# Half of an item's token products moved behind the next item's slice logits

## The edit

In every step but the last, the product of the second half of the features (`token_half(1, ...)`) is taken out of its place behind the turned maxima and in front of the next queries. It now runs in the following step, behind that step's logits and in front of the norms. `sum_psum` counts there. The last step still runs both halves together.

```diff
+                    def token_half(c, u, L=L, last=False):
+
+                        return pe.matmul(bank[bSum + c][:, :], y[:, u, c * 128:(c + 1) * 128], L, start=False, stop=last,
+                                         skip_group_check=True)
+
                     def tokens(n, u, L=L, last=False):
 
-                        for c in range(DC):
-                            mm = pe.matmul(bank[bSum + c][:, :], y[:, u, c * 128:(c + 1) * 128], L, start=False, stop=last,
-                                           skip_group_check=True)
-                        mm.then_inc(sum_psum, 1)
+                        token_half(0, u, L, last)
+                        token_half(1, u, L, last).then_inc(sum_psum, 1)
...
-                    def step(i, j, k, ahead, final=False):
+                    def step(i, j, k, ahead, final=False, first=False):
                         u, n, odd = j % U, 2 * k + j // U, j % 2
                         v, w, nv = (u + 1) % U, (u + 2) % U, n + 1 if u == U - 1 else n
                         spread(i)
                         logits(i)
+                        if not first:
+                            token_half(1, (u - 1) % U).then_inc(sum_psum, 1)
                         norms(i + 1)
                         if ahead:
                             turn(i + 1, v)
...
                             logits(i + 1, bF2, yT2)
                             tokens(i, u)
                             return
-                        tokens(i, u)
+                        token_half(0, u)
                         if ahead:
                             queries(i + 2, w, nv)
                         mix(i + 1)
...
-                        step(i, i % LU, i // LU, True)
+                        step(i, i % LU, i // LU, True, first=i == 0)
```

## The computation

```python
edge_index = jnp.stack([src, dst])
xn = _layernorm(x)
x = x + gnn(xn, edge_index, ...) + mix(xn[None], ...)[0]
x = x + ffn(_layernorm(x)[None], ...)[0]

# gnn: h = xn @ W.T + b; per edge v = leaky_relu(a1[row] + a2[col]); softmax over the edges of a row;
#      out[row] = sum att * h[col]
# mix: q, k = elu(.) + 1; out = (q @ (k^T v)) / (q . sum k); out @ wo + bo
# ffn, the slice attention (8 heads, 64 slices):
slice_weights = softmax((x_mid @ W_slice + b_slice) / temp, axis=-1)
slice_norm = slice_weights.sum(axis=2)
slice_token = einsum('bhnc,bhng->bhgc', fx_mid, slice_weights) / (slice_norm + 1e-5)
# ... attention among the slices, and back to the nodes through slice_weights
```

## Baseline

| | |
|---|---|
| median of 3 runs | 2278.75 us (2272.06 to 2281.39) |
| profiled execution: its time, its span | 2280.88 us, 2279.1 us |
| PE busy (share) | 1455.4 us (64%) |
| DVE busy | 1266.8 us (56%) |
| POOL busy | 1052.6 us (46%) |
| ACT busy | 708.2 us (31%) |
| mean granted TensorE clock | 0.802 |
| gather loop | about 450 to 2130 us |

### One profiled run, no edit

How to read it: one execution, slowest core, us unless ns; L and a number is a source line. 1 busy time by engine, 2 the same in 40 slices (tenths; PEclk the granted TensorE clock), 3 DMA queues, 4 the chain that set the end, 5 groups by cost and what they waited for, 6 DMA issues and landing times. The chain is left out here.

```text
span 2279.1 us, 27811 instructions
## 1 busy us (share of the span) xinstructions
PE 1455.4 (64%) x8420; PEld 1095.4 (48%) x8420; DVE 1266.8 (56%) x3983; ACT 708.2 (31%) x2021; POOL 1052.6 (46%) x1166
## 2 busy tenths in 40 slices
PE   4899994365564565564664665654654655647899
PEld 3687883143353453443443443443443543435577
DVE  8988881265464464454554554554554654546634
ACT  6344440133232232232332332332332332323300
POOL 8377776443544534544544544444435435342000
PEclk8899995587777877777877877877877777778989
DMA  7111214222322322322322222223223223221073
GB/s 181 35 51 53 62 51 102 61 71 65 89 69 72 86 69 73 87 69 75 82 69 77 80 69 80 78 67 83 77 65 89 74 63 87 63 80 47 19 223 117
DMA packets 112710, 177.18 MB, mean 78 GB/s; under 512 B 36114, under 2 KB 84625, under 8 KB 112561
## 3 DMA queue, kind: packets, MB, share of 16 engines
q0 software_dynamic: 43184, 109.96, 18.2%
q1 hardware_dynamic: 52963, 44.64, 7.3%
q10 hardware_dynamic: 16414, 20.81, 2.9%
HBM read 139.68 MB, written 35.65 MB: 77 GB/s over the span
## 5 line engine op out<-in xcount | busy, mean ns | idle before, releaser
L1202 POOL DMA_INDIRECT big<-node_table,rest x825 | 782.6, 949 | 239.3 <-issue 227.0
L1288 PE MATMUL psum<-big 128*125 128x257 f32 x1700 | 398.9, 388 | 38.5 <-DVE big L1825 37.9
L1307 PE MATMUL psum<-rest 65*125 65x512 bf16 x52 | 34.6, 666 | 563.4 <-ACT big L1444 563.4
L1288 PEld LDWEIGHTS psum<-big 128*125 128x125 f32 x1700 | 316.1, 191 | 92.9 <-DVE big L1825 45.4
L1200 POOL TENSOR_TENSOR rest<-rest 1x1 f32<-1x1 f32 x100 | 19.4, 194 | 679.9 <-PE psum L1288 654.3
L1438 ACT ACTIVATE rest<-big,rest 128x125 f32<-128x125 bf16 x850 | 268.4, 490 | 133.7 <-DVE rest L1773 133.7
L1643 DVE TENSOR_SCALAR rest<-psum,rest 128x125 f32<-128x125 f32 x100 | 30.1, 344 | 481.9 <-remote 419.2
L1307 PEld LDWEIGHTS psum<-rest 65*125 65x125 bf16 x52 | 9.1, 176 | 589.9 <-ACT big L1444 589.8
L1444 ACT COPY big<-psum 128x250 f32<-128x250 f32 x52 | 19.1, 367 | 685.9 <-remote 681.8
L1309 PE MATMUL psum<-rest,big 128*125 128x512 f32 x208 | 179.1, 1014 | 0.0
L1825 DVE TENSOR_SCALAR big<-big,rest 128x125 f32<-128x125 bf16 x850 | 168.8, 277 | 0.0
(11 more groups left out here) (437 smaller groups left out, 2879.2 us busy)
## 6 DMA issues: line engine op xcount, KB each, us to landing
big<-node_table,rest POOLq DMA_INDIRECT x825
slice_weights<-rest ACTq DMA_DIRECT2D x51, 252.0 KB
big<-slice_weights SPq DMA_DIRECT2D x50, 252.0 KB, 3.6
node_table<-big SPq DMA_DIRECT2D x50, 126.0 KB
normalised_turned<-big SPq DMA_DIRECT2D x50, 125.0 KB
rest<-normalised_turned SPq DMA_DIRECT2D x50, 125.0 KB
out_dram<-rest ACTq DMA_DIRECT2D x50, 125.0 KB
X<-in_x_dram SPq DMA_DIRECT2D x5, 1120.0 KB
```

Of the source, the lines that this page charges most:

```text
L1202: pool.indirect_dma_start(Gt[:, u, q * TW:(q + 1) * TW], None, table, bass.IndirectOffsetOnAxis(ap=item[:, u, 2 * q:2 * q + 1], axis=0)).t ...
L1288: mm = pe.matmul(bank[bAgg][0:R, 0:D + 1], P[:, u, q, :], Gt[:, at, q * TW:q * TW + D + 1], start=q == 0, stop=q == Q - 1)
L1307: pe.matmul(bank[to][0:R, :], ones3[:, 0:R], bias3, start=True, stop=False)
```

## Measured

Change in run time: +0.46%.

The changed kernel takes 2288.92 us (median of 19 runs, 2280.11 to 2294.33) against 2278.13 us (2271.84 to 2284.39, 19 runs) before: a ratio of 1.0046, 95% interval 1.0033 to 1.0058. It is 10.8 us slower, and lies inside the range of 2232 to 2300 us, but the forecast was a small gain. The profiled execution spans 2285.8 us against 2279.1 us.

What follows compares the result with a forecast made beforehand. The loop was taken as bounded by a ring of gathers, the resumed chain and POOL's release. A gain of 0 to 0.9 us less a loss of 0 to 0.3 was taken as 0.15 us, 50 x 0.15 = 8 us: 2270 us, range 2232 to 2300.

Steps and rivals of the forecast that it cites:

- The loop as a ring of gathers and the chain behind them: Gather loop, about 50 items at 33 to 34 us: gathers, then the resumed chain, then POOL freed for the next gathers.
- The sign it was read from: End of the idle stretch: VectorE reads the queries at 1243.87, 10.70 us late, just as the item's last gather is issued.
- The work taken away in front of the queries: Two of four token matmul records leave the place ahead of the stall: a gain of 0 to 0.9 us an item.
- a net gain of 8 us: Whole loop: gain less loss taken as 0.15 us an item over 50 items; faster by over 0.5% given 0.40.
- The wait for L: Behind the logits, the subtraction writing L must wait for the moved half: held by 0 to 0.3 us an item.
- The way to a slower end: Moved half at half clock, 1.7 us, holds L, edge sums and next gathers 0.6 us: 30 us more, 2309 us; slower 0.22.

## Review

### Why the forecast of a small gain was wrong

**The main cause.** The kernel lost 10.8 us because the moved half, at half clock, outlasts the time that was free behind the logits and holds back the edge sums and the gathers behind them. What ends last in the trace is the wait for the single buffer `L`: the subtraction that writes the next `L` (the softmax of the slice logits) must wait until the half has read the old one. With the clock up, the half is just done when VectorE has finished the maxima (0.69 us). In 12 of 46 steps TensorE's granted clock is still 0.50 for most or all of the half, which then takes 1.7 to 1.9 us in place of 1.02, while VectorE stands idle for 0.9 to 1.1 us. The trace has 15.4 us of this wait in 24 steps, and none before. Those 12 steps are 0.9 us longer each than the steps of the kernel before, 10.5 us together. With the half moved to the head of the step instead, ahead of the idle stretch, the kernel took 2274.6 us and lost nothing; with both halves behind the logits the wait was 62.9 us and the time 2323.9 us.

**How much of it is `L`: open.** The same long half also pushes back the turning of the next item, which TensorE must do before the edge sums. In the 12 steps the turning ends 7.4 to 7.9 us behind the copy of the turned y. An estimate from these ends is that without any wait for `L` the edge sums would have started at 7.3 to 7.7 us, not at the measured 7.7 to 7.9, against 6.8 or 7.0 before: TensorE's own order would have kept about two thirds of the delay in these steps. With the half in the same place but reading another tile, so that the subtraction had nothing to wait for, the kernel took 2271.7 us, 17 us less than the changed one and 0.2% less than before. That trace had 4 long halves and not 12, though, and a step with one was still 0.7 to 0.9 us longer. So the length of the half at half clock, in that place, is shown as the cause; the split between `L` and TensorE's order is not.

**The loop as a ring of gathers and the chain behind them: right.** The forecast said that the idle stretch ends with the gathers, whatever TensorE does in front of it. The copy of the turned y starts 2.8 to 2.9 us (median) behind the last gather in all six traces. The sign it was read from held by luck: VectorE's read of the queries fell together with the last gather in the step that was looked at, but in another step of the changed kernel it came at 1209.15 us with four gathers still to be issued, and the copy again 2.95 us behind the last one.

**The work taken away in front of the queries, 0 to 0.9 us gained an item, taken as slightly more than the loss: this is the step that failed.** With the second half left out altogether the kernel took 2276.3 us, a gain of 1.9 us in 2278, or 0.04 us an item, with an interval that includes zero. The forecast named the reason itself (work ahead of a stretch that ends with the gathers is swallowed) and still counted on a net gain of 8 us, which only this term could give. Taken at zero, its own sum would have read 0 to 15 us slower, which is where the 10.8 us lie.

**The wait for L, 0 to 0.3 us an item: right on average, wrong in its shape.** 15.4 us over 46 steps are 0.33 us each, about the upper bound. But it isn't 0.3 us in every item: it is under 0.25 us in 28 of the 46, and 0.9 to 1.1 us in 12. The bound came from one step, in which the clock was up early: the granted clock was 0.50 in 1248 to 1251 us and 0.94 in 1251 to 1254 us of the trace of before.

**The way to a slower end, the half at half clock holding L and the edge sums for 0.6 us in every item, 2309 us: the mechanism that happened, at a wrong count.** The hold is 0.9 to 1.1 us where it happens, and it happens in 12 of 46 steps, since the clock rises at another point of each step. This mechanism, and not the swallowed gain alone, is what made the kernel slower. The forecast gave a loss of over 0.5% a chance of 0.22; the measured one is 0.46%.

**The split itself costs nothing.** With the half at the head of the next step, ahead of the spread and so still in front of the idle stretch, the kernel took 2274.6 us, ratio 0.9989 (0.9964 to 1.0015) to before.

### What to carry to other kernels

Before moving work out of a stretch, ask what ends that stretch. If it ends with another engine's transfers, as here, work in front of it costs nothing, and moving it out gains nothing. Leaving it out altogether shows this in one run. Work that reads a single buffer holds back the next write of that buffer, and it holds back whatever stands behind it on its own engine: price both. Its length counts at the clock that is granted there, read over many steps and not from one: in the changed kernel the logits, the first long matmuls behind the idle stretch, begin at 1.2 GHz in every step.

A run that takes one wait away says what the wait cost only if the rest is alike. Here the number of long halves changed with it, from 12 to 4, so the time came back without telling which of the two paths had cost it.

### What was not expected of the hardware

The granted clock rises at no fixed point of the step. In the changed kernel it came between 3.3 and 6.7 us behind the copy of the turned y, and with it the same two records took 1.02 to 1.92 us. So the share of slow work differs from step to step and from one kernel to the next: 12 long halves in the trace of the changed kernel, 4 in the one with other data in the same place. That the loop's period decides it is a guess; no run varied the period alone.

TensorE's records and its signals part in the idle stretch. In the changed kernel the turned y (L1300) is recorded at 1201.63 and its copy by ScalarE starts at 1217.58:

```profile
1201.63 0.38 PE L1300 MATMUL psum<-rest,big 125*128 125x125 f32 x2
...
1217.58 0.37 ACT L1449 COPY big<-psum 128x250 f32<-128x250 f32 x1 [15.89 <-remote]
```

The Trainium skill, "Perfetto Trace Analysis", Tensor Engine Instruction, says that the end of a matmul in a profile is estimated and the signal follows the write to PSUM. That agrees in kind, but it doesn't explain 16 us. What ties these signals to the end of the gathers was not tried and stays open.
